# Selective-scan layer on eight Trainium2 cores: the product with C and its first halving add go from VectorE to GpSimd

## The chip, the cores and the metric

The kernel runs on all 8 cores of one Trainium2 chip. Each core computes one of the 8 sequences of the batch, with its own copy of the weights, and the cores exchange nothing. The metric is the device time in microseconds of the slowest core. Two runs of the kernel before took 8146.05 and 8429.04 us (median 8287.54).

## The reference, cut to what matters

Per sequence (L = 2048 tokens, D = 1024, inner width 2048, 16 states) a Mamba-like layer is followed by a mixture of experts:

```python
xz = einsum('bld,de->ble', layernorm(x), in_proj_w)
x_, z = split(xz, 2)
x_ = silu(causal_conv4(x_) + conv_b)
bcd = einsum('ble,ep->blp', x_, x_proj_w)
Bm, C = bcd[..., :16], bcd[..., 16:32]
dt = softplus(bcd[..., -1:] * dt_w + dt_b)
dA = exp(dt[..., None] * -exp(A_log))
dBx = (dt * x_)[..., None] * Bm[:, :, None, :]
# over time, per channel d and state n
h_t = dA_t * h + dBx_t
y_t = einsum('bdn,bn->bd', h_t, C_t)
y = (y + x_ * D) * silu(z)
x = x + layernorm(einsum('ble,ed->bld', y, out_proj_w))
x = x + layernorm(moe(layernorm(x)))   # 15 experts and a shared one
```

The change concerns only the part from `dBx` to `y`, and the buffers around it.

## The kernel before, in words

The program is one straight sequence per engine, written out by hand: each `block.vector`, `block.scalar`, `block.tensor`, `block.sync` or `block.gpsimd` function appends instructions to that engine's stream, and counters (`c_t` for TensorE, `c_s` ScalarE, `c_v` VectorE, `d_gp` and `d_sy` for DMAs) order the streams. Nothing is scheduled by a tool, so an instruction that waits holds everything behind it on its engine.

First the weights are cast to bf16 and written to scratch in HBM. Then the 2048 tokens are worked through in 8 chunks of 256 (`c`), and after every second chunk the scan runs over a superchunk of 512 tokens (`sc_i`, 4 of them). Channels lie in 16 groups of 128 partitions (`NG`, index `g_`).

Per chunk: GpSimd issues the DMAs of x into `xc` (L344, cast to bf16 on the way). ScalarE (`f_ln1sq`) copies `xc` to `m_xbf` (L356) and squares it into `m_xsq` (L357), eight tiles of 128x256 each, and TensorE sums both over partitions (L285, L289) for the first layernorm. Input projection (L415), convolution (L468 to L479, VectorE), silu (L495) and the small projection (L509) follow.

Per superchunk: ScalarE copies B and C, repeated over 128 partitions, into `brep` and `crep` (L571, L597; 16 x 512 f16 each). Then `f_dtda` on ScalarE makes `m_dtg` once per group and `m_da` once per state (L632, two buffers), and `f_scan` on VectorE does, for each group: `m_wdt` (L647); for each of 16 states `m_dbx` (L658) and the scan (L662) into `h_buf[:, n, :]`; the last column into `h_last` (L666); `h_buf *= crep` over all 16x512 elements (L668); four halving adds (L670, L673, L676, L679); the skip term (L681) into `y_tmp`, f32; and the gate (L686) into `y_g`. Every step waits for the one before it. `h_buf` is single, so the next group's first scan follows the last add.

TensorE takes `y_g` of each group as it comes (L736, first half of the output projection); the second half runs after the last group, with weights by DMA (L719). The second layernorm and the residual (L796, L800, L803, with `y_tmp` as scratch) end the superchunk, and the x of the next two chunks is loaded only then. The mixture of experts runs after the fourth superchunk, in its own buffers; the change does not touch it.

Of the kernel before, what the change touches and what calls it, by code (L numbers as in the profile page):

```python
# [45 lines left out]
def build_program():  # L46
# [47 lines left out]
    with st:  # L94
# [3 lines left out]
        def sem(name):  # L98
            return Tok(st.enter_context(nc.semaphore(name)))
# [16 lines left out]
        k_d = sb("k_d", (128, NG))  # L116
# [20 lines left out]
        block = st.enter_context(nc.Block())  # L137
        tk = {}
# [96 lines left out]
        with ms:  # L235
            def msb(name, shape, dt=F32):
                return ms.enter_context(nc.sbuf_tensor(name, list(shape), dt))

            xc = msb("xc", (128, 2, ND, TC), BF16)
            m_xbf = msb("m_xbf", (128, ND, TC), BF16)  # L240
            m_xsq = msb("m_xsq", (128, ND, TC), BF16)
            m_xln = msb("m_xln", (128, ND, TC), BF16)
            w_kt = msb("w_kt", (128, 2, 512), BF16)
# [88 lines left out]
            for c in range(NCH):  # L332
                sc_i = c // 2
# [28 lines left out]
                ln_emit("ln1", c, [m_xbf[:, k, :] for k in range(ND)],  # L362
                        [m_xsq[:, k, :] for k in range(ND)], D,
                        (c_s, tk[("sq", "ln1", c)]))
                stat_free = (c_t, tk[("stat", "ln1", c)])
# [15 lines left out]
                for mg in range(8):  # L381
# [217 lines left out]
                rep_free = (c_s, tk[("crep", sc_i, NS - 1)])  # L599

                _sb = c_v.n
                for g_ in range(NG):
                    tk[("wdt", sc_i, g_)] = _sb + 41 * g_ + 1
                    for n in range(NS):
                        tk[("dbx", sc_i, g_ * NS + n)] = _sb + 41 * g_ + 2 + 2 * n
                        tk[("scan", sc_i, g_ * NS + n)] = _sb + 41 * g_ + 3 + 2 * n
                    tk[("hcp", sc_i, g_)] = _sb + 41 * g_ + 34
                    tk[("yg", sc_i, g_)] = _sb + 41 * (g_ + 1)
                tk[("scandone", sc_i)] = _sb + 41 * NG
                tk[("ygdone", sc_i)] = _sb + 41 * NG  # L610
# [26 lines left out]
                def f_scan(v, sc_i=sc_i):  # L637
                    v.wait_ge(c_s.h, tk[("evac", 2 * sc_i + 1, 7)])
                    v.wait_ge(c_s.h, tk[("siludone", 2 * sc_i + 1)])
                    if sc_i >= 1:  # L640
                        v.wait_ge(c_t.h, tk[("uproj", sc_i - 1)])
                    for g_ in range(NG):
                        v.wait_ge(c_s.h, tk[("dt", sc_i, g_)])
                        if g_ >= 1:
                            v.wait_ge(c_v.h, tk[("yg", sc_i, g_ - 1)])
                        assert tk[("wdt", sc_i, g_)] == c_v.inc(
                            v.tensor_mul(m_wdt[:], m_dtg[:], x_post[:, g_, :]))  # L647
                        if g_ == 0:
# [23 lines left out]
                        v.wait_ge(c_v.h, t1)  # L672
                        t1 = c_v.inc(v.tensor_add(h_buf[:, 0:4, :], h_buf[:, 0:4, :],  # L673
                                                  h_buf[:, 4:8, :]))
                        v.wait_ge(c_v.h, t1)
                        t1 = c_v.inc(v.tensor_add(h_buf[:, 0:2, :], h_buf[:, 0:2, :],  # L676
                                                  h_buf[:, 2:4, :]))
                        v.wait_ge(c_v.h, t1)
                        t1 = c_v.inc(v.tensor_add(h_buf[:, 0, :], h_buf[:, 0, :], h_buf[:, 1, :]))  # L679
                        v.wait_ge(c_v.h, t1)  # L680
                        t1 = c_v.inc(v.scalar_tensor_tensor(y_tmp[:], x_post[:, g_, :],  # L681
                                                            k_d[:, g_:g_ + 1],
                                                            h_buf[:, 0, :], AL.mult, AL.add))
                        v.wait_ge(c_v.h, t1)
                        assert tk[("yg", sc_i, g_)] == c_v.inc(
                            v.tensor_mul(y_g[:, g_, :], y_tmp[:], z_s[:, g_, :]))  # L686
                    assert tk[("scandone", sc_i)] == c_v.n
# [650 lines left out]
```

## Time and profile before

| what | value |
|---|---|
| device time of the profiled execution | 8140.04 us |
| its span, slowest core | 8138.4 us |
| spans of the eight cores | 8111.6 to 8138.4 us |
| median of two runs | 8287.54 us (8146.05 and 8429.04) |
| busy, of the span | DVE 46%, PE 36%, ACT 25%, POOL 2% |

The profile is of one execution, on the slowest core. DVE is VectorE, ACT ScalarE, PE TensorE, POOL GpSimd. Busy shares are averages over stages that have different limits; a stage is read by itself, in a window.

### The profile page before, as it was taken

The numbers are of one execution on the slowest core, as the hardware profiler recorded it, in microseconds if no ns is written. First come the engines' busy times: TensorE is split into PE (matmuls) and PEld (weight loads), VectorE is DVE, ScalarE is ACT, GpSimd is POOL, SyncE is SP. The second block draws the span as 40 slices with busy tenths as digits, with TensorE's granted clock in tenths as the row PEclk, the third lists the DMA queues.
The fourth block names the chain that finished last, engine by engine and source line by source line (L and its number), as shares of the span: only waits on it lengthen the run. The fifth ranks groups of instructions, "written<-read, shape, count | busy, mean of one in ns | idle before, by whom it ended". The sixth has DMA issues, their size and how long they took to land.

```text
span 8138.4 us, 45922 instructions; the slowest of 8 cores (8111.6 to 8138.4 us)
## 1 busy us (share of the span) xinstructions
PE 2958.0 (36%) x11908; PEld 1238.2 (15%) x11908; DVE 3719.2 (46%) x5093; ACT 2030.5 (25%) x2980; POOL 180.3 (2%) x348
## 2 busy tenths in 40 slices
PE   0331001331001331001331001157777777777774
PEld 0110000110000110000110000023333323332331
DVE  0026886226886226996227886322222222222224
ACT  2123332123232123222123222321222122222222
POOL 0000000000000000000000000000000000000000
PEclk9955555555555555555555555578888888888886
DMA  5210000110000110000110000011211121112101
GB/s 158 80 42 2 3 3 13 47 42 2 3 3 13 47 42 2 4 3 13 47 42 2 3 4 11 11 42 48 77 42 42 51 74 42 42 42 76 49 31 42
DMA packets 162337, 272.44 MB, mean 33 GB/s; under 512 B 19311, under 2 KB 121968, under 8 KB 161025
## 3 DMA queue, kind: packets, MB, share of 16 engines
q0 software_dynamic: 49536, 163.60, 5.9%
q1 hardware_dynamic: 112546, 105.92, 4.3%
q8 instruction: 102, 1.67, 0.1%
q14 instruction: 153, 1.25, 0.0%
HBM read 252.67 MB, written 20.97 MB: 34 GB/s over the span
## 4 chain that ended last, share of the span: by engine, by line
DVE 41%; PE 29%; DMA 11%; ACT 9%; issue 7%; DVEq 1%; POOL 1%; SPq 1%; ACTq 0%; POOLq 0%
DVE h_buf L662 16%; PE p_w L1173 13%; PE p_h L1099 8%; DVE m_dbx L658 5%; DMA w_kt<-scr_in 5%; PE p_proj L415 4%; DVE h_buf L668 3%; DMA f_stage<-e_w 3%; DVE conv_acc L473 2%; DVE f_wb L1072 2%; DVE h_buf L670 2%; DVE f_he L1145 2%; DVE h_buf L673 1%; POOL f_stage L1060 1%; DMA cast_stage<-w_out 1%
## 5 line engine op out<-in xcount | busy, mean ns | idle before, releaser
L632 ACT ACTIVATE m_da<-m_dtg,k_a 128x512 f16<-128x512 f16 x1024 | 738.4, 721 | 1848.2 <-DVE h_buf L662 1838.9
L736 PE MATMUL p_proj<-y_g,w_kt 128*128 128x512 bf16 x512 | 191.6, 517 | 2681.6 <-DVE y_g L686 2630.8
L1173 PE MATMUL p_w<-f_he,f_wb 128*128 128x512 bf16 x4096 | 1028.9, 415 | 366.6 <-DVE f_he L1145 356.9
L1099 PE MATMUL p_h<-f_xln,f_wb 128*128 128x512 bf16 x4096 | 940.5, 390 | 268.5 <-DVE f_wb L1072 243.5
L662 DVE TENSOR_TENSOR_SCAN h_buf<-m_da,h_last,m_dbx 128x512 f16<-128x512 f16 x768 | 985.4, 1283 | 83.2 <-DVE m_dbx L658 4.1
L415 PE MATMUL p_proj<-m_xln,w_kt 128*128 128x256 bf16 x2048 | 488.9, 410 | 485.6 <-DMA w_kt<-scr_in 262.1
L1205 DVE TENSOR_TENSOR f_acc<-p_w,f_acc 128x512 bf16<-128x512 f32 x480 | 332.1, 692 | 706.8 <-PE p_w L1173 647.5
L1173 PEld LDWEIGHTS p_w<-f_he,f_wb 128*128 128x128 bf16 x4096 | 420.9, 105 | 946.9 <-issue 562.9
L1099 PEld LDWEIGHTS p_h<-f_xln,f_wb 128*128 128x128 bf16 x4096 | 404.1, 100 | 796.1 <-issue 353.1
L1115 ACT ACT_TABLE_LOAD x64 | 82.1, 1283 | 1633.2 <-PE p_h L1099 1633.2
L658 DVE TENSOR_TENSOR m_dbx<-m_wdt,brep 128x512 f16<-128x512 f16 x1024 | 435.4, 425 | 111.7 <-DVE h_buf L662 3.2
L736 PEld LDWEIGHTS p_proj<-y_g,w_kt 128*128 128x128 bf16 x512 | 50.2, 115 | 2822.9 <-issue 2810.1
L1145 DVE TENSOR_TENSOR f_he<-f_he,f_cwrep 128x4096 bf16<-128x4096 bf16 x60 | 137.5, 2291 | 740.4 <-ACT f_cwrep L1137 740.4
L468 DVE TENSOR_SCALAR conv_acc<-x_pre,k_conv_w 128x256 f32<-128x256 bf16 x128 | 44.5, 347 | 906.2 <-ACT x_pre L440 470.3
L1115 ACT ACTIVATE f_he<-p_h,k_eb 128x512 bf16<-128x512 f32 x480 | 324.8, 687 | 406.1 <-PE p_h L1099 405.4
L1072 DVE CAST f_wb<-f_stage 128x1024 bf16<-128x1024 f32 x256 | 159.8, 688 | 442.4 <-DMA f_stage<-e_w 395.8
L415 PEld LDWEIGHTS p_proj<-m_xln,w_kt 128*128 128x128 bf16 x2048 | 237.0, 131 | 739.4 <-issue 665.1
L662 DVE TENSOR_TENSOR_SCAN h_buf<-m_da,m_dbx 128x512 f16<-128x512 f16 x256 | 313.7, 1225 | 26.4
L668 DVE TENSOR_TENSOR h_buf<-h_buf,crep 128x8192 f16<-128x8192 f16 x64 | 283.2, 4425 | 6.7
L296 DVE TENSOR_SCALAR rowa<-p_st 1x256 f32<-1x256 f32 x16 | 6.6, 412 | 564.3 <-PE p_st L289 564.3
L473 DVE SCALAR_TENSOR_TENSOR conv_acc<-x_pre,k_conv_w,conv_acc 128x253 f32<-128x253 bf16 (+2 forms) x384 | 185.4, 483 | 41.5 <-DVE conv_acc L479 1.2
L1060 POOL DMA_DIRECT2D f_stage<-e_w x240 | 125.1, 528 | 2330.7 <-DVE f_wb L1072 2311.9
(144 smaller groups left out, 2279.1 us busy)
## 6 DMA issues: line engine op xcount, KB each, us to landing
f_stage<-e_w POOLq DMA_DIRECT2D x240, 512.0 KB, 5.2
w_kt<-scr_in SPq DMA_DIRECT2D x512, 128.0 KB, 2.0
cast_stage<-w_in POOLq DMA_DIRECT2D x8, 2048.0 KB, 10.8
w_kt<-scr_out SPq DMA_DIRECT2D x128, 128.0 KB, 2.0
scr_in<-cast_bf SPq DMA_DIRECT2D x64, 128.0 KB
cast_stage<-w_out POOLq DMA_DIRECT2D x16, 512.0 KB, 4.5
f_stage<-s_w POOLq DMA_DIRECT2D x16, 512.0 KB, 5.8
out<-f_out SPq DMA_DIRECT2D x32, 256.0 KB, 2.2
```

The lines of the kernel that those rows point to most:

```text
L415: inst = t.matmul(p_proj[:, j * 512:j * 512 + TC], w_kt[:, wpar, j * 128:(j + 1) * 128], m_xln[:, k, :], start=(k == 0), stop=(k == 7))
L473: t1 = c_v.inc(v.scalar_tensor_tensor(conv_acc[:, cp, off:TC], x_pre[:, g_, 0:TC - off], k_conv_w[:, g_, kk:kk + 1], conv_acc[:, cp, off:T ...
L632: s.activation(m_da[:, dpar, :], m_dtg[:], ACT.Exp, scale=k_a[:, g_, n:n + 1]))
L658: v.tensor_mul(m_dbx[:], m_wdt[:], brep[:, n, :]))
L662: v.tensor_tensor_scan(h_buf[:, n, :], m_da[:, dpar, :], m_dbx[:], init, AL.mult, AL.add))
L668: t1 = c_v.inc(v.tensor_mul(h_buf[:], h_buf[:], crep[:]))
L1072: c_v.inc(v.tensor_copy(f_wb[:, slot, hh * 4 + j, :], f_stage[:, j, :]))
L1099: inst = t.matmul(p_h[:, j * TF:(j + 1) * TF], f_wb[:, s1, k, (hmg * 2 + j) * 128:(hmg * 2 + j + 1) * 128], f_xln2[:, k, ts:ts + TF], star ...
L1115: s.activation(f_he[:, hp, m, :], p_h[:, j * TF:(j + 1) * TF], ACT.Relu, bias=b1[:, m:m + 1]))
L1145: v.tensor_mul(f_he[:, hp], f_he[:, hp], bcast))
L1173: inst = t.matmul(p_w2[:, j * TF:(j + 1) * TF], f_wb[:, s2, k, (dmg * 2 + j) * 128:(dmg * 2 + j + 1) * 128], f_he[:, hp, k, :], start=(k = ...
L1205: tok = c_v.inc(v.tensor_add(f_acc[:, m, ts:ts + TF], p_w2[:, j * TF:(j + 1) * TF], f_acc[:, m, ts:ts + TF]))
```

## The change

The product with `crep` and the first halving add leave `f_scan` and become a function of their own on GpSimd, `f_gps`, with a counter `c_g`. `h_buf` has two halves, used in turn by even and odd groups; the remaining adds, skip term and gate of group g-1 (`fin`) follow the scans of group g. `m_xbf` goes (TensorE reads `xc` itself), `y_g` becomes another name for `z_s`, and `y_tmp` is f16. Two waits move: `z_s` waits for the output projection instead of for the gate, and the wait for `crep` goes from VectorE to GpSimd.

```diff
-            m_xbf = msb("m_xbf", (128, ND, TC), BF16)
+            y_g = z_s
-            h_buf = msb("h_buf", (128, NS, SC), F16)
+            h_buf = msb("h_buf", (128, 2, NS, SC), F16)
-            y_tmp = msb("y_tmp", (128, SC))
-            y_g = msb("y_g", (128, NG, SC), BF16)
+            y_tmp = msb("y_tmp", (128, SC), F16)
...
-                        c_s.inc(s.copy(m_xbf[:, dtile, :], xc[:, par, dtile, :]))
...
-                                s.wait_ge(c_v.h, tk[("ygdone", sc_i - 1)])
+                                s.wait_ge(c_t.h, tk[("uproj", sc_i - 1)])
...
+                    def fin(gg):
+                        gp = gg % 2
+                        v.wait_ge(c_g.h, tk[("gps", sc_i, gg)])
+                        t1 = c_v.inc(v.tensor_add(h_buf[:, gp, 0:4, :], h_buf[:, gp, 0:4, :],
+                                                  h_buf[:, gp, 4:8, :]))
...
+                            v.tensor_mul(y_g[:, gg, :], y_tmp[:], z_s[:, gg, :]))
...
-                            v.tensor_copy(h_last[:, g_, :], h_buf[:, :, SC - 1]))
-                        v.wait_ge(c_v.h, tk[("hcp", sc_i, g_)])
-                        t1 = c_v.inc(v.tensor_mul(h_buf[:], h_buf[:], crep[:]))
-                        v.wait_ge(c_v.h, t1)
-                        t1 = c_v.inc(v.tensor_add(h_buf[:, 0:8, :], h_buf[:, 0:8, :],
-                                                  h_buf[:, 8:16, :]))
...
+                            v.tensor_copy(h_last[:, g_, :], h_buf[:, gpar, :, SC - 1]))
+                        if g_ >= 1:
+                            fin(g_ - 1)
+                    fin(NG - 1)
...
+                def f_gps(g, sc_i=sc_i):
+                    g.wait_ge(c_s.h, tk[("crep", sc_i, NS - 1)])
+                    for g_ in range(NG):
+                        gpar = g_ % 2
+                        g.wait_ge(c_v.h, tk[("hcp", sc_i, g_)])
+                        t1 = c_g.inc(g.tensor_mul(h_buf[:, gpar], h_buf[:, gpar], crep[:]))
+                        g.wait_ge(c_g.h, t1)
+                        assert tk[("gps", sc_i, g_)] == c_g.inc(
+                            g.tensor_add(h_buf[:, gpar, 0:8, :], h_buf[:, gpar, 0:8, :],
+                                         h_buf[:, gpar, 8:16, :]))
+                block.gpsimd(f_gps)
```

VectorE's stream at the end of a group, before: the last scan, the column copy, then product, four adds, skip term, gate, and the next group's `m_wdt`. (A scan is listed here under the name SCALAR_TENSOR_TENSOR.)

```order
265 L662 SCALAR_TENSOR_TENSOR h_buf<-m_da,m_dbx 128x512
266 L666 COPY h_last<-h_buf 128x16
267 L668 TENSOR_TENSOR h_buf<-h_buf,crep 128x8192
268 L670 TENSOR_TENSOR h_buf<-h_buf 128x4096
269 L673 TENSOR_TENSOR h_buf<-h_buf 128x2048
270 L676 TENSOR_TENSOR h_buf<-h_buf 128x1024
271 L679 TENSOR_TENSOR h_buf<-h_buf 128x512
272 L681 SCALAR_TENSOR_TENSOR y_tmp<-x_post,k_d,h_buf 128x512
273 L686 TENSOR_TENSOR y_g<-y_tmp,z_s 128x512
274 L647 TENSOR_TENSOR m_wdt<-m_dtg,x_post 128x512
```

The same place in the changed kernel, at the end of the second group; its last five operations before `m_wdt` belong to the first group.

```order
299 L693 SCALAR_TENSOR_TENSOR h_buf<-m_da,m_dbx 128x512
300 L697 COPY h_last<-h_buf 128x16
301 L657 TENSOR_TENSOR h_buf<-h_buf 128x2048
302 L661 TENSOR_TENSOR h_buf<-h_buf 128x1024
303 L664 TENSOR_TENSOR h_buf<-h_buf 128x512
304 L667 SCALAR_TENSOR_TENSOR y_tmp<-x_post,k_d,h_buf 128x512
305 L672 TENSOR_TENSOR z_s<-y_tmp,z_s 128x512
306 L680 TENSOR_TENSOR m_wdt<-m_dtg,x_post 128x512
```

The rows of 8192 and 4096 elements have left VectorE. GpSimd's stream in the changed kernel, around the first superchunk's scan (before, the loads of x stood there with nothing between them):

```order
13 L347 DMA xc<-x 128x256 x7
14 L714 UNCONDITIONAL_BRANCH
15 L709 TENSOR_TENSOR h_buf<-h_buf,crep 128x8192 [waits c_s,c_v]
16 L712 TENSOR_TENSOR h_buf<-h_buf 128x4096 [waits c_g]
17 L709 TENSOR_TENSOR h_buf<-h_buf,crep 128x8192 [waits c_v]
18 L712 TENSOR_TENSOR h_buf<-h_buf 128x4096 [waits c_g]
```

Sixteen such pairs stand there per superchunk, ahead of the next loads of x.

## Rows read from the trace of the kernel before

**Rows 1.** The page: busy time, then DVE, POOL and TensorE clock in 40 slices
```profile
PE 2958.0 (36%) x11908; PEld 1238.2 (15%) x11908; DVE 3719.2 (46%) x5093; ACT 2030.5 (25%) x2980; POOL 180.3 (2%) x348
...
DVE  0026886226886226996227886322222222222224
...
POOL 0000000000000000000000000000000000000000
PEclk9955555555555555555555555578888888888886
```

**Rows 2.** The page: the chain that ended last, by engine and line
```profile
DVE 41%; PE 29%; DMA 11%; ACT 9%; issue 7%; DVEq 1%; POOL 1%; SPq 1%; ACTq 0%; POOLq 0%
DVE h_buf L662 16%; PE p_w L1173 13%; PE p_h L1099 8%; DVE m_dbx L658 5%; DMA w_kt<-scr_in 5%; PE p_proj L415 4%; DVE h_buf L668 3%; DMA f_stage<-e_w 3%; DVE conv_acc L473 2%; DVE f_wb L1072 2%; DVE h_buf L670 2%; DVE f_he L1145 2%; DVE h_buf L673 1%; POOL f_stage L1060 1%; DMA cast_stage<-w_out 1%
```

**Rows 3.** Busy time by stage: a scan stage, then the experts
```profile
1885.00:2573.00 688.00, 28.51 (x62) 6.82 (x63) 614.97 (x656) 204.05 (x287) 0.00 (x0) 0.50 0.01 3
...
5090.00:8138.00 3048.00, 2084.12 (x8636) 866.29 (x8636) 812.38 (x1196) 678.34 (x888) 133.44 (x256) 0.83 0.13 47
```

**Rows 4.** Groups of VectorE instructions in that scan stage, busy us, mean ns
```profile
L662 DVE TENSOR_TENSOR_SCAN h_buf<-m_da,h_last,m_dbx 128x512 f16<-128x512 f16 x256 | 328.5, 1283 | 28.1 <-DVE m_dbx L658 1.8
L658 DVE TENSOR_TENSOR m_dbx<-m_wdt,brep 128x512 f16<-128x512 f16 x256 | 108.8, 425 | 28.6 <-DVE h_buf L662 1.4 <-ACT m_da L632 0.5 <-DVE m_wdt L647 0.5
L668 DVE TENSOR_TENSOR h_buf<-h_buf,crep 128x8192 f16<-128x8192 f16 x16 | 70.8, 4425 | 1.7
L670 DVE TENSOR_TENSOR h_buf<-h_buf 128x4096 f16<-128x4096 f16 x16 | 36.7, 2292 | 1.7
...
L686 DVE TENSOR_TENSOR y_g<-y_tmp,z_s 128x512 bf16<-128x512 f32 x16 | 11.1, 692 | 1.7
...
L647 DVE TENSOR_TENSOR m_wdt<-m_dtg,x_post 128x512 f16<-128x512 f16 x16 | 6.8, 425 | 58.5 <-ACT m_dtg L622 56.9
```

**Rows 5.** VectorE in order of time, end of a group: start us, length us
```profile
2518.14 4.42 DVE L668 TENSOR_TENSOR h_buf<-h_buf,crep 128x8192 f16<-128x8192 f16 x1
2522.67 2.29 DVE L670 TENSOR_TENSOR h_buf<-h_buf 128x4096 f16<-128x4096 f16 x1
2525.07 1.23 DVE L673 TENSOR_TENSOR h_buf<-h_buf 128x2048 f16<-128x2048 f16 x1
...
2528.58 0.69 DVE L686 TENSOR_TENSOR y_g<-y_tmp,z_s 128x512 bf16<-128x512 f32 x1
2529.37 0.43 DVE L647 TENSOR_TENSOR m_wdt<-m_dtg,x_post 128x512 f16<-128x512 f16 x1
```

**Rows 6.** All engines in order of time: the product of two following groups
```profile
1917.01 4.42 DVE L668 TENSOR_TENSOR h_buf<-h_buf,crep 128x8192 f16<-128x8192 f16 x1
...
1956.23 0.76 ACT L617 ACTIVATE m_spt<-p_dtr,k_dtb,k_dtw 128x512 f16<-128x512 f32 x1
1957.08 0.63 ACT L622 ACTIVATE m_dtg<-m_spt 128x512 f16<-128x512 f16 x1
...
1959.72 4.43 DVE L668 TENSOR_TENSOR h_buf<-h_buf,crep 128x8192 f16<-128x8192 f16 x1
```

**Rows 7.** ACT in order of time: squares alone, then copies and squares
```profile
1392.82 2.56 ACT L777 ACTIVATE m_xsq<-m_u 128x256 bf16<-128x256 bf16 x8
...
1450.54 0.40 ACT L356 COPY m_xbf<-xc 128x256 bf16<-128x256 bf16 x1
...
1455.13 0.41 ACT L357 ACTIVATE m_xsq<-xc 128x256 bf16<-128x256 bf16 x1
```

**Rows 8.** Groups of VectorE instructions, whole program
```profile
L803 DVE TENSOR_TENSOR x<-xc,y_tmp 128x256 bf16<-128x256 bf16 x64 | 27.2, 425 | 7.4 <-DVE y_tmp L800 0.9
```

**Rows 9.** GpSimd's issues of the expert weights: count, duration ns min/median/max
```profile
L1060 POOL DMA_DIRECT2D f_stage<-e_w x240: 527/527/537, 5401.1 to 7847.0; - x120
```

More of the change, by code:

```diff
@@ L105, in build_program @@
         c_v = sem("c_v")
+        c_g = sem("c_g")
         c_o0 = sem("c_o0")
@@ L274, in build_program @@
             stat_free = None
+            for _sc in range(NSC):
+                for _g in range(NG):
+                    tk[("gps", _sc, _g)] = 32 * _sc + 2 * (_g + 1)
             def ln_emit(tag, idx, srcs_bf, srcs_sq, dim, sq_tok):
@@ L360, in build_program @@
                 block.scalar(f_ln1sq)
-                ln_emit("ln1", c, [m_xbf[:, k, :] for k in range(ND)],
+                ln_emit("ln1", c, [xc[:, par, k, :] for k in range(ND)],
                         [m_xsq[:, k, :] for k in range(ND)], D,
@@ L601, in build_program, with _fin_seq @@
                 _sb = c_v.n
+                _seq = []
+                def _fin_seq(gg):
+                    _seq.extend([("t2", gg), ("t3", gg), ("t4", gg),
+                                 ("stt", gg), ("yg", gg)])
                 for g_ in range(NG):
-                    tk[("wdt", sc_i, g_)] = _sb + 41 * g_ + 1
+                    _seq.append(("wdt", g_))
                     for n in range(NS):
[L605 to L610, printed above, removed]
+                        _seq.append(("dbx", g_ * NS + n))
+                        _seq.append(("scan", g_ * NS + n))
+                    _seq.append(("hcp", g_))
+                    if g_ >= 1:
+                        _fin_seq(g_ - 1)
+                _fin_seq(NG - 1)
+                for _i, (_nm, _id) in enumerate(_seq):
+                    tk[(_nm, sc_i, _id)] = _sb + _i + 1
+                tk[("scandone", sc_i)] = tk[("hcp", sc_i, NG - 1)]
+                tk[("ygdone", sc_i)] = tk[("yg", sc_i, NG - 1)]
                 def f_dtda(s, sc_i=sc_i):
@@ L641, in f_scan @@
                         v.wait_ge(c_t.h, tk[("uproj", sc_i - 1)])
+                    def fin(gg):
[3 more added lines that the diff above has]
+                                                  h_buf[:, gp, 4:8, :]))
+                        assert t1 == tk[("t2", sc_i, gg)]
+                        v.wait_ge(c_v.h, t1)
+                        t1 = c_v.inc(v.tensor_add(h_buf[:, gp, 0:2, :], h_buf[:, gp, 0:2, :],
+                                                  h_buf[:, gp, 2:4, :]))
+                        v.wait_ge(c_v.h, t1)
+                        t1 = c_v.inc(v.tensor_add(h_buf[:, gp, 0, :], h_buf[:, gp, 0, :],
+                                                  h_buf[:, gp, 1, :]))
+                        v.wait_ge(c_v.h, t1)
+                        t1 = c_v.inc(v.scalar_tensor_tensor(y_tmp[:], x_post[:, gg, :],
+                                                            k_d[:, gg:gg + 1],
+                                                            h_buf[:, gp, 0, :], AL.mult, AL.add))
+                        v.wait_ge(c_v.h, t1)
+                        assert tk[("yg", sc_i, gg)] == c_v.inc(
+                            v.tensor_mul(y_g[:, gg, :], y_tmp[:], z_s[:, gg, :]))
                     for g_ in range(NG):
+                        gpar = g_ % 2
                         v.wait_ge(c_s.h, tk[("dt", sc_i, g_)])
-                        if g_ >= 1:
-                            v.wait_ge(c_v.h, tk[("yg", sc_i, g_ - 1)])
+                        if g_ == 0:
+                            v.wait_ge(c_s.h, tk[("brep", sc_i, NS - 1)])
                         assert tk[("wdt", sc_i, g_)] == c_v.inc(
                             v.tensor_mul(m_wdt[:], m_dtg[:], x_post[:, g_, :]))
-                        if g_ == 0:
-                            v.wait_ge(c_s.h, tk[("crep", sc_i, NS - 1)])
                         for n in range(NS):
@@ L661, in f_scan @@
                             assert tk[("scan", sc_i, i)] == c_v.inc(
-                                v.tensor_tensor_scan(h_buf[:, n, :], m_da[:, dpar, :],
+                                v.tensor_tensor_scan(h_buf[:, gpar, n, :], m_da[:, dpar, :],
                                                      m_dbx[:], init, AL.mult, AL.add))
@@ L665, in f_scan @@
                         assert tk[("hcp", sc_i, g_)] == c_v.inc(
-                            v.tensor_copy(h_last[:, g_, :], h_buf[:, :, SC - 1]))
-                        v.wait_ge(c_v.h, tk[("hcp", sc_i, g_)])
-                        t1 = c_v.inc(v.tensor_mul(h_buf[:], h_buf[:], crep[:]))
-                        v.wait_ge(c_v.h, t1)
-                        t1 = c_v.inc(v.tensor_add(h_buf[:, 0:8, :], h_buf[:, 0:8, :],
-                                                  h_buf[:, 8:16, :]))
-                        v.wait_ge(c_v.h, t1)
@@ L673, in f_scan @@
[L673 to L686, printed above, removed]
@@ L687, in f_scan @@
-                    assert tk[("scandone", sc_i)] == c_v.n
-                block.vector(f_scan)
+                            v.tensor_copy(h_last[:, g_, :], h_buf[:, gpar, :, SC - 1]))
+                        if g_ >= 1:
+                            fin(g_ - 1)
+                    fin(NG - 1)
+                    assert tk[("ygdone", sc_i)] == c_v.n
+                block.vector(f_scan)
+                def f_gps(g, sc_i=sc_i):
+                    g.wait_ge(c_s.h, tk[("crep", sc_i, NS - 1)])
+                    for g_ in range(NG):
+                        gpar = g_ % 2
+                        g.wait_ge(c_v.h, tk[("hcp", sc_i, g_)])
[4 more added lines that the diff above has]
+                                         h_buf[:, gpar, 8:16, :]))
```

## Prediction

> **What bounds the kernel now.** I read the page first. The forty slices [rows 1] show four repeats of a tall block of DVE (8 and 9 tenths) with a low stretch between them, and then the experts, where DVE is at 2. POOL shows 0 tenths throughout. The chain of waits gives DVE 41% of the span, and the lines of the scan lead it: L662, L658, L668, L670 [rows 2]. The table by stage settles it: in a scan stage of 688 us DVE is busy 615 us, ACT 204 us, PE 29 us and POOL not at all [rows 3]. The missing 73 us of DVE are gaps of about 0.1 us between instructions that wait for each other. So in the four scan stages (about 2.7 of 8.1 ms) VectorE's own sequence is the time: one microsecond off it is one microsecond off the kernel, and one microsecond of VectorE held up is one added. From one group's product to the next is 1959.72 - 1917.01 = 42.7 us [rows 6], 64 times in all.
>
> **What leaves VectorE.** By starts, the product takes 2522.67 - 2518.14 = 4.53 us and the first add 2525.07 - 2522.67 = 2.40 us [rows 5], 6.93 us per group, 64 x 6.93 = 443 us. The gate L686 reads f32 `y_tmp` and takes 692 ns; with `y_tmp` in f16 it has the form of L647, two 16-bit inputs of mixed kind at 425 ns [rows 4]: 0.267 us x 64 = 17 us. Together 460 us, 7.2 us per group, and VectorE's own sequence would be 42.7 - 7.2 = 35.5 us per group. The remaining three adds, skip and gate still stand on it, only one group later. ACT does not become late: it makes the next group's `m_dtg` at 1957.08 while VectorE still does the last scan of this one [rows 6], and after the change it has the five operations of `fin`, from 2525.07 to 2529.37 less the gate's gain, 4.0 us [rows 5], to run in. That is less cover than today's 11 us, and enough, as `m_dtg` is ready before the last scan ends.
>
> **What leaves ScalarE and the tail.** Eight copies and eight squares run from 1450.54 to 1455.54, 5.00 us; eight squares alone take 2.56 us [rows 7]. TensorE's sums wait for them, and nothing else runs there, so 2.4 us x 8 chunks = 20 us go. L803 gets 16-bit inputs only. The fast form costs (4425 - 425) / (8192 - 512) = 0.521 ns per element and 158 ns fixed [rows 4], so 0.29 us for 256 elements instead of 425 ns [rows 8]: 0.13 x 64 = 8 us. L796 and L800 read PSUM and stay. Together 28 us.
>
> **The moved waits** cost nothing in my sum. `z_s` is written by ScalarE after it has evacuated the projection in its own stream, so the new wait is already met there. The wait for `crep` left VectorE, but `m_dtg`, which VectorE needs first, is behind the `crep` copies in ScalarE's stream. The next loads of x now stand behind GpSimd's 32 operations, but they wait for the end of the superchunk anyway, which waits for `fin`. Upper bound of all this: the 57 us of idle before the first L647 of a stage [rows 4] stay.
>
> **What arrives on GpSimd.** No row shows it computing. Its pair handles 8192 + 4096 elements per partition. From below, at the fastest rate of such rows, it costs what VectorE needs, 4.43 + 2.29 = 6.7 us [rows 4]. From above, the slowest rate at which any long row here combines two f16 inputs is the scan, 1283 ns for 512 elements, 2.51 ns per element: 12288 x 2.51 = 30.8 us. I take the scan's rate with the fixed part of 158 ns removed, (1283 - 158) / 512 = 2.2 ns per element: 18.2 us for the product and 9.2 us for the add, P = 27.3 us per group (an estimate). I go near the upper row because VectorE's fast rate is a special form of its own: with one f32 input L686 already takes 692 ns where L647 takes 425 ns [rows 4], and no row shows that GpSimd has such a form. The Trainium skill (GPSIMD Engine Reference, section "Elementwise — side-by-side cycle accounting") has 4497 ns for a two-input add of 2048 f32 elements; by it the pair would cost 27.0 us, and the sum would be the same within 20 us; no row here shows it.
>
> **Beside or instead.** Now the question is whether these 27.3 us lie beside VectorE's work. If they do, they are hidden: 27.3 is less than 35.5. If the two engines can't both read SBUF, they are added. Every operation of VectorE in the stage but the 128x16 column copy reads two SBUF tensors, as do both of GpSimd's. The trace has no row that shows two such operations at once: POOL is 0.00 in the scan stage [rows 3]. The only POOL work beside a busy VectorE are DMA issues, steady at 527 to 537 ns over 240 of them [rows 9], which read no tile, so they exclude neither answer. The two ends are therefore nothing taken from VectorE and all 27.3 us taken per group.
>
> The Trainium skill speaks against this change: in SBUF — State Buffer, section "Who interferes with whom", it says that a VectorE instruction with two SBUF inputs contends with a GpSimd instruction that reads SBUF, and that the one that started first keeps the interface for its whole length. By that rule all of it is added; no row here shows it. By the rows alone either end is open, and I take the end where all is added as the likeliest, because both of GpSimd's operations and nearly every one of VectorE's in this stage draw on SBUF twice.
>
> The sum then, from the profiled execution's 8140 us: + 64 x 27.3 = + 1747; - 460; - 28: **9399, say 9400 us**. One group takes 35.5 + 27.3 = 62.8 us instead of 42.7. Who waits for whom does not matter: if VectorE's scans are held while GpSimd works, or GpSimd until VectorE pauses at `fin`, the two times add. The profiled execution lies at the lower of the two runs shown (8146 us); their median of 8288 holds one much longer run, and against that median the change would be + 13%.
>
> **Rivals.** (1) *Side by side* (the side opposite to my forecast). GpSimd works under the next group's scans and takes nothing. Then 460 + 28 us go, and only the last pair of each superchunk is exposed: VectorE has `fin` of group 14 (4.0 us) to do and then waits 27.3 - 4.0 = 23.3 us, four times, 93 us. 8140 - 488 + 93 = 7745 us. For it: POOL idle in these stages, and a cover of 35.5 us for 27.3. The point from which it decides: (8140 - 7745) / 64 = 6.2 us per group may be taken from VectorE before the gain is gone, so at least 21 us of each pair must be hidden. (2) *Stretched*: VectorE is slowed while GpSimd works, but both get on. Half of the pair's time taken gives the middle, (7745 + 9399) / 2 = 8572 us; between a quarter and three quarters it is 8160 to 8990. The rows speak neither for nor against it; it needs an interface that is shared piece by piece. (3) *GpSimd is the bound*: side by side, but its pair takes more than 35.5 us, 2.9 ns per element, slower than the scan row. At 45 us per pair a group takes 45 instead of 42.7, and each superchunk ends one VectorE group (35.5 us) later: 8140 + 64 x 2.3 + 4 x 35.5 - 28 = 8401 us.
>
> **How the numbers follow.** Added in full 0.64, side by side 0.18, stretched 0.14, GpSimd the bound 0.04. A measurement of this kernel tells about 2% from no change, 163 us, so the limits are 7977 and 8303. Side by side is faster (0.18), a sliver of the stretched case too: faster 0.19. Within 2% are the weakest stretched cases and GpSimd at some 43 us: 0.05. Slower 0.76. The range leaves out the side-by-side case (0.18) and reaches down to 8150, the lower end of the stretched one. Its upper end is the scan's whole rate, 8140 + 64 x 30.8 - 488 = 9623, and some way beyond, 9950, where a pair costs 35.9 us, since nothing in the rows caps GpSimd. The likeliest case's own range is 9150 to 9900.
>
> **What would show it.** Added in full: in a scan stage, single rows of VectorE's scan or `m_dbx` of some 18 and 9 us, or gaps of that length, once each per group; starts of one group to the next 60 to 66 us apart; a scan stage of 1000 us instead of 688. Side by side: the scan at 1283 ns throughout, groups 35.5 us apart, an idle of 23 us before the last `fin`. The gate at 425 ns, the copies to `m_xbf` gone and the residual's add at 0.29 us hold in every case. The forecast is wrong if scans keep 1283 ns while POOL is busy; its size is wrong if POOL's pair is far from 27 us.

## The result, and the profile after

The changed kernel takes 9089.56 us (median of 11 runs; the kernel before, beside it, 8162.2 us). In some executions of either kernel the cores of one die, or of both, take some per cent longer at a lower granted clock, and every ratio here compares the executions without that. The ratio is 1.1162, 95% interval 1.1116 to 1.1209: 11.6% slower, where 9400 us were forecast against the profiled 8140, 15.5% slower. The profiled execution of the changed kernel took 9094.77 us, with a span of 9093.2 us.

The page of the changed kernel, busy time and four of the lines over 40 slices, to be read against [rows 1]:

```profile
PE 2983.3 (33%) x11908; PEld 1241.2 (14%) x11908; DVE 4710.1 (52%) x4965; ACT 2011.1 (22%) x2916; POOL 1754.3 (19%) x476
...
DVE  0119999126999524999722899943222222222224
...
POOL 0004444002444201444300344410000000000000
PEclk9955555555555555555555555555988888888877
```

DVE has fewer instructions than before (4965 against 5093) and is busy 991 us longer. A plain offload would show the opposite. The blocks of the scan stages have gone from 8 and 6 tenths to 9, and POOL's 4 tenths lie under them. The experts at the right have not changed.

The costliest groups of the changed kernel on both engines, whole program (columns: line, operation, operands, count | busy us, mean ns | idle before):

```profile
L693 DVE TENSOR_TENSOR_SCAN h_buf<-m_da,h_last,m_dbx 128x512 f16<-128x512 f16 x768 | 1007.8, 1312 | 82.5 <-DVE m_dbx L689 3.2
L661 DVE TENSOR_TENSOR h_buf<-h_buf 128x1024 f16<-128x1024 f16 x64 | 950.8, 14857 | 6.7
L689 DVE TENSOR_TENSOR m_dbx<-m_wdt,brep 128x512 f16<-128x512 f16 x1024 | 496.4, 485 | 111.8 <-DVE h_buf L693 3.2 <-ACT m_da L643 2.1 <-ACT m_dtg L633 0.5
L664 DVE TENSOR_TENSOR h_buf<-h_buf 128x512 f16<-128x512 f16 x64 | 470.7, 7355 | 6.7
...
L693 DVE TENSOR_TENSOR_SCAN h_buf<-m_da,m_dbx 128x512 f16<-128x512 f16 x256 | 321.2, 1255 | 27.1 <-DVE m_dbx L689 0.9
...
L657 DVE TENSOR_TENSOR h_buf<-h_buf 128x2048 f16<-128x2048 f16 x64 | 93.8, 1465 | 0.3 <-issue 0.3
...
L672 DVE TENSOR_TENSOR z_s<-y_tmp,z_s 128x512 bf16<-128x512 f16 x64 | 27.2, 425 | 7.0 <-DVE y_tmp L667 0.5
```

```profile
L709 POOL TENSOR_TENSOR h_buf<-h_buf,crep 128x8192 f16<-128x8192 f16 x64 | 1051.4, 16428 | 3791.1 <-DVE h_last L697 3791.1
L712 POOL TENSOR_TENSOR h_buf<-h_buf 128x4096 f16<-128x4096 f16 x64 | 522.2, 8160 | 9.2
```

The same two adds in the kernel before, whole program:

```profile
L676 DVE TENSOR_TENSOR h_buf<-h_buf 128x1024 f16<-128x1024 f16 x64 | 44.3, 692 | 7.0 <-DVE h_buf L673 0.5
...
L679 DVE TENSOR_TENSOR h_buf<-h_buf 128x512 f16<-128x512 f16 x64 | 27.2, 425 | 6.6
```

An add of 1024 elements (L661) has a mean of 14.9 us; its twin L676 before took 0.69 us. An add of 512 (L664) has 7.4 us instead of 0.42. Nothing is reported as waiting: the idle in front of each group is 6.7 us over all 64 instructions. That is the trap of this profile: being held by the other engine is written into the *length* of an instruction, as busy time, not as idle with a releaser, so the list of waits says nothing of it.

VectorE and GpSimd of the changed kernel in order of time (start, length):

```profile
2207.24 0.18 DVE L697 COPY h_last<-h_buf 128x16 f16<-128x16 f16 x1
2207.34 1.23 DVE L657 TENSOR_TENSOR h_buf<-h_buf 128x2048 f16<-128x2048 f16 x1
2207.56 16.50 POOL L709 TENSOR_TENSOR h_buf<-h_buf,crep 128x8192 f16<-128x8192 f16 x1 [30.61 <-DVE h_last L697]
2208.67 15.93 DVE L661 TENSOR_TENSOR h_buf<-h_buf 128x1024 f16<-128x1024 f16 x1
2224.20 8.17 POOL L712 TENSOR_TENSOR h_buf<-h_buf 128x4096 f16<-128x4096 f16 x1
2224.71 7.94 DVE L664 TENSOR_TENSOR h_buf<-h_buf 128x512 f16<-128x512 f16 x1
2232.75 0.75 DVE L667 SCALAR_TENSOR_TENSOR y_tmp<-x_post,k_d,h_buf 128x512 f16<-128x512 bf16 x1
...
2265.47 16.50 POOL L709 TENSOR_TENSOR h_buf<-h_buf,crep 128x8192 f16<-128x8192 f16 x1 [33.10 <-DVE h_last L697]
```

The column copy releases GpSimd. VectorE's first add is already running and keeps its length; GpSimd's product has its row from 2207.56 to 2224.06, and L661, an add that takes 0.69 us alone, ends half a microsecond later, at 2224.60. GpSimd waits too: this product has 16.50 us, and 15.65 us in e7 below, where nothing holds it; the 0.85 us between them is about the part of L657 that it meets. The same repeats with GpSimd's add (to 2232.37) and L664 (to 2232.65). So the two engines take turns, one long instruction at a time. A group is 2265.47 - 2207.56 = 57.9 us (before 42.7 [rows 6], forecast 62.8), and the scan stage, from VectorE's first operation to the end of its last at 3050.1, 929 us (before 688 [rows 3]); the window below has 10 us more, in which VectorE is idle:

```profile
2121.00:3060.00 939.00, 33.29 (x72) 7.97 (x72) 864.88 (x624) 207.55 (x292) 393.27 (x32) 0.50 0.01 3
```

**The account.** VectorE is held by the sum over lines of busy time now less that of the same work before: L661 906.5, L664 443.5, L689 61.0, L693 29.9, L657 15.4, together 1456 us, 22.8 us per group. A second count agrees: VectorE is busy 4710.1 us here and 3253.3 us in e3 below, with the same 4965 instructions and none of them held, 1456.8 us less. Then 8140 - 443 - 17 - 28 + 1456 = 9108 us against the measured 9095.

### The profile page after: what moved, and what is told of

Read it like the earlier page. It is cut to its first block, busy times and chain, and to the rows that moved or that the text cites. A ratio compares the mean times of both kernels' runs of the same rounds, so it can differ in the third digit from the quotient of the medians.

```text
span 9093.2 us, 45802 instructions; the slowest of 8 cores (9069.0 to 9093.2 us)
## 1 busy us (share of the span) xinstructions
PE 2983.3 (33%) x11908; PEld 1241.2 (14%) x11908; DVE 4710.1 (52%) x4965; ACT 2011.1 (22%) x2916; POOL 1754.3 (19%) x476
## 4 chain that ended last, share of the span: by engine, by line
DVE 47%; PE 27%; DMA 9%; ACT 8%; issue 6%; DVEq 1%; POOL 1%; SPq 0%; ACTq 0%; POOLq 0%
DVE h_buf L693 15%; PE p_w L1199 11%; DVE h_buf L661 10%; PE p_h L1125 8%; DVE m_dbx L689 6%; DVE h_buf L664 5%; DMA w_kt<-scr_in 4%; PE p_proj L417 4%; DMA f_stage<-e_w 2%; DVE conv_acc L475 2%; DVE f_wb L1098 2%; DVE f_he L1171 2%; DVE h_buf L657 1%; DMA cast_stage<-w_out 1%; ACT L1163 1%
## 5 line engine op out<-in xcount | busy, mean ns | idle before, releaser
L709 POOL TENSOR_TENSOR h_buf<-h_buf,crep 128x8192 f16<-128x8192 f16 x64 | 1051.4, 16428 | 3791.1 <-DVE h_last L697 3791.1
L762 PE MATMUL p_proj<-z_s,w_kt 128*128 128x512 bf16 x512 | 191.5, 516 | 3656.3 <-DVE z_s L672 3603.7
L693 DVE TENSOR_TENSOR_SCAN h_buf<-m_da,h_last,m_dbx 128x512 f16<-128x512 f16 x768 | 1007.8, 1312 | 82.5 <-DVE m_dbx L689 3.2
L661 DVE TENSOR_TENSOR h_buf<-h_buf 128x1024 f16<-128x1024 f16 x64 | 950.8, 14857 | 6.7
L762 PEld LDWEIGHTS p_proj<-z_s,w_kt 128*128 128x128 bf16 x512 | 50.0, 114 | 3797.7 <-issue 3784.6
L689 DVE TENSOR_TENSOR m_dbx<-m_wdt,brep 128x512 f16<-128x512 f16 x1024 | 496.4, 485 | 111.8 <-DVE h_buf L693 3.2
L712 POOL TENSOR_TENSOR h_buf<-h_buf 128x4096 f16<-128x4096 f16 x64 | 522.2, 8160 | 9.2
L664 DVE TENSOR_TENSOR h_buf<-h_buf 128x512 f16<-128x512 f16 x64 | 470.7, 7355 | 6.7
L1141 ACT ACT_TABLE_LOAD x64 | 82.1, 1283 | 1628.6 <-PE p_h L1125 1628.6
## 6 DMA issues: line engine op xcount, KB each, us to landing
cast_stage<-w_in POOLq DMA_DIRECT2D x8, 2048.0 KB, 10.6
```

Source lines behind the costliest of these rows:

```text
L661: t1 = c_v.inc(v.tensor_add(h_buf[:, gp, 0:2, :], h_buf[:, gp, 0:2, :], h_buf[:, gp, 2:4, :]))
L664: t1 = c_v.inc(v.tensor_add(h_buf[:, gp, 0, :], h_buf[:, gp, 0, :], h_buf[:, gp, 1, :]))
L693: v.tensor_tensor_scan(h_buf[:, gpar, n, :], m_da[:, dpar, :], m_dbx[:], init, AL.mult, AL.add))
L709: t1 = c_g.inc(g.tensor_mul(h_buf[:, gpar], h_buf[:, gpar], crep[:]))
L712: g.tensor_add(h_buf[:, gpar, 0:8, :], h_buf[:, gpar, 0:8, :], h_buf[:, gpar, 8:16, :]))
L1141: s.activation(f_he[:, hp, m, :], p_h[:, j * TF:(j + 1) * TF], ACT.Relu, bias=b1[:, m:m + 1]))
```

## The experiments

The theory: a VectorE instruction with two SBUF inputs and a GpSimd instruction that reads SBUF exclude each other, so the times add. The rivals: the rest of the change costs (late order, two halves); any GpSimd work or its semaphores hold VectorE; only the long operations do; a fixed cost per hand-over.

### e1_defer and e2_small: the change without GpSimd, and the small edits alone

In e1 the changed kernel's late finish does the two operations itself:

```diff
                     def fin(gg):
                         gp = gg % 2
-                        v.wait_ge(c_g.h, tk[("gps", sc_i, gg)])
...
+                        t1 = c_v.inc(v.tensor_mul(h_buf[:, gp], h_buf[:, gp], crep[:]))
+                        v.wait_ge(c_v.h, t1)
+                        t1 = c_v.inc(v.tensor_add(h_buf[:, gp, 0:8, :], h_buf[:, gp, 0:8, :],
+                                                  h_buf[:, gp, 8:16, :]))
...
-                block.gpsimd(f_gps)
```

> Everything of the change but the engine: two halves of h_buf, finishing one group late, y_g in z_s, f16 y_tmp, no m_xbf; product and first add are VectorE's again, at the head of the late finish. Theory (the loss is VectorE held by GpSimd): the rest of the change is worth what the prediction gave it, 17 + 28 = 45 us, so 8095 us, ratio 0.994, and no VectorE row is longer than before. Rival (the late order or the two halves cost): slower than before.

e2 puts only these, and the first layernorm's reading of `xc` itself, into the kernel before:

```diff
-            m_xbf = msb("m_xbf", (128, ND, TC), BF16)
...
+            y_g = z_s
...
-            y_tmp = msb("y_tmp", (128, SC))
-            y_g = msb("y_g", (128, NG, SC), BF16)
+            y_tmp = msb("y_tmp", (128, SC), F16)
...
-                        c_s.inc(s.copy(m_xbf[:, dtile, :], xc[:, par, dtile, :]))
...
-                                s.wait_ge(c_v.h, tk[("ygdone", sc_i - 1)])
+                                s.wait_ge(c_t.h, tk[("uproj", sc_i - 1)])
```

> The kernel before with only the small edits (y_g in z_s, f16 y_tmp, no m_xbf, the z_s wait). Both theories: 8140 - 45 = 8095 us, ratio 0.994: gate at 425 ns, residual add at 292 ns, eight copies gone per chunk. If it differs from the run with the late order, the difference is the order's own cost.

Measured: e1 ratio 0.9952 (0.9853 to 1.005), lowest run 8076.42 us; e2 ratio 0.9927 (0.9901 to 0.9953), lowest 8085.79 us. Both fit the 45 us of the prediction (ratio 0.994), and both lie within 2% of the kernel before. Groups of VectorE in e1, whole program:

```profile
L658 DVE TENSOR_TENSOR h_buf<-h_buf,crep 128x8192 f16<-128x8192 f16 x64 | 283.2, 4425 | 6.9 <-DVE h_last L703 1.2
L660 DVE TENSOR_TENSOR h_buf<-h_buf 128x4096 f16<-128x4096 f16 x64 | 146.7, 2292 | 6.7
...
L667 DVE TENSOR_TENSOR h_buf<-h_buf 128x1024 f16<-128x1024 f16 x64 | 44.3, 692 | 6.7
L670 DVE TENSOR_TENSOR h_buf<-h_buf 128x512 f16<-128x512 f16 x64 | 27.2, 425 | 7.0 <-DVE h_buf L667 0.5
```

Same order, same halves, these rows at their old length. So the loss comes with the move to GpSimd. That the late order is free is known only to e1's interval, some 40 us to either side.

### e3_write and e4_copy: GpSimd writes only, or reads one input

```diff
-                        t1 = c_g.inc(g.tensor_mul(h_buf[:, gpar], h_buf[:, gpar], crep[:]))
+                        c_p.n += 1
+                        g.memset(h_buf[:, gpar], 0.0).then_inc(c_p.h, 1)
+                        g.wait_ge(c_p.h, c_p.n)
+                        t1 = c_g.inc(g.memset(h_buf[:, gpar], 0.0))
...
-                            g.tensor_add(h_buf[:, gpar, 0:8, :], h_buf[:, gpar, 0:8, :],
-                                         h_buf[:, gpar, 8:16, :]))
+                            g.memset(h_buf[:, gpar, 0:8, :], 0.0))
```

> GpSimd's two operations become three fills with zero of the same places (8192, 8192 and 4096 elements): it writes and reads nothing. Left out: the product with C and the first add. Theory (both engines must READ SBUF to collide): VectorE's scans stay at 1.28 us and its adds at 0.69 and 0.42 us while GpSimd is busy; with fills of F us in all the time is 8140 - 488 + 4 x (F - 4), 7650 to 7750 us. Rival (any GpSimd work, or its semaphores, holds VectorE): VectorE rows as long as the fills again.

Measured: 7691.73 us median, profiled 7683.72, ratio 0.9438 (0.9415 to 0.946). e3 in order of time:

```profile
1833.89 6.93 POOL L711 MEMSET h_buf<- 128x8192 f16 x1 [14.06 <-DVE h_last L698]
1835.03 0.69 DVE L662 TENSOR_TENSOR h_buf<-h_buf 128x1024 f16<-128x1024 f16 x1
1835.82 0.42 DVE L665 TENSOR_TENSOR h_buf<-h_buf 128x512 f16<-128x512 f16 x1
1840.93 6.92 POOL L713 MEMSET h_buf<- 128x8192 f16 x1
1847.98 3.51 POOL L716 MEMSET h_buf<- 128x4096 f16 x1
```

This kernel leaves out the product with C and the first add. GpSimd works 17.4 us per group, behind the same waits and one more, and VectorE's two adds run inside it at full speed. The rival "any GpSimd work or its semaphores" falls. With F = 17.4 the expectation gives 8140 - 488 + 4 x 13.4 = 7706 us. This is also the side-by-side case, seen with fills in place of the real work.

In e4 the two operations are copies out of `crep`; the product with C and the first add are left out here too:

```diff
-                        t1 = c_g.inc(g.tensor_mul(h_buf[:, gpar], h_buf[:, gpar], crep[:]))
+                        t1 = c_g.inc(g.tensor_copy(h_buf[:, gpar], crep[:]))
...
+                            g.tensor_copy(h_buf[:, gpar, 0:8, :], crep[:, 8:16, :]))
```

> GpSimd's two operations become copies with one SBUF input (8192 and 4096 elements out of crep). Left out: the product with C and the first add. Theory (GpSimd's reading of SBUF is enough): VectorE is still held for each copy's whole length, once per copy and group, and the time is 8140 - 488 + 64 x (length of both copies, less about 1 us). Rival (only two-input operations of GpSimd collide): VectorE rows at their own length, about 7700 us.

Measured: two runs, 8252.63 us (profiled) and 8384.41 us. e4 in order of time:

```profile
2210.38 7.60 POOL L709 COPY h_buf<-crep 128x8192 f16<-128x8192 f16 x1 [33.37 <-DVE h_last L697]
2211.21 7.31 DVE L661 TENSOR_TENSOR h_buf<-h_buf 128x1024 f16<-128x1024 f16 x1
2218.11 3.87 POOL L712 COPY h_buf<-crep 128x4096 f16<-128x4096 f16 x1
2218.62 3.63 DVE L664 TENSOR_TENSOR h_buf<-h_buf 128x512 f16<-128x512 f16 x1
```

One input is enough: the adds are held for nearly each copy's length. Summed as above VectorE is held 9.8 us per group for copies of 11.7 us in all; 8140 - 488 + 64 x 9.8 = 8279 us, 26 us over the measured. e3 and e4 differ in whether GpSimd reads, and that decides.

### e5_order: other VectorE instructions beside GpSimd

```diff
+                        if g_ >= 1:
+                            fin(g_ - 1)
+                        if g_ < NG - 1:
+                            v.wait_ge(c_s.h, tk[("dt", sc_i, g_ + 1)])
+                            assert tk[("wdt", sc_i, g_ + 1)] == c_v.inc(
+                                v.tensor_mul(m_wdt[:], m_dtg[:], x_post[:, g_ + 1, :]))
                         assert tk[("hcp", sc_i, g_)] == c_v.inc(
                             v.tensor_copy(h_last[:, g_, :], h_buf[:, gpar, :, SC - 1]))
-                        if g_ >= 1:
-                            fin(g_ - 1)
```

> Late finish and the next group's m_wdt moved ahead of the column copy that releases GpSimd, so that m_dbx and the first scan of the next group meet GpSimd's operations instead of the two adds. Theory (times add, whoever is held): the same as the changed kernel within 1%, ratio 1.11 to 1.12 to before; the long rows move from the adds (15.9 and 7.9 us) to one m_dbx and one scan per group. Rival (the adds in place on the same h_buf are what collides): the long rows vanish and the time falls towards 7750 us.

Measured: 9097.04 us, ratio 1.1147 (1.1107 to 1.1187), the same as the changed kernel. e5 in order of time:

```profile
2150.41 0.43 DVE L691 TENSOR_TENSOR m_dbx<-m_wdt,brep 128x512 f16<-128x512 f16 x1
2150.54 15.78 POOL L715 TENSOR_TENSOR h_buf<-h_buf,crep 128x8192 f16<-128x8192 f16 x1 [458.60 <-ACT m_da L645]
2150.94 16.46 DVE L695 TENSOR_TENSOR_SCAN h_buf<-m_da,h_last,m_dbx 128x512 f16<-128x512 f16 x1
```

Now a scan is 16.46 us long, on the other half of `h_buf`, while the add of 1024 elements is back at 692 ns. It doesn't matter which of these instructions meets GpSimd or whether they touch the same half; the sum stays.

### e6_split: short GpSimd instructions

```diff
-                        t1 = c_g.inc(g.tensor_mul(h_buf[:, gpar], h_buf[:, gpar], crep[:]))
+                        for n in range(NS):
+                            g.tensor_mul(h_buf[:, gpar, n, :], h_buf[:, gpar, n, :],
+                                         crep[:, n, :]).then_inc(c_p.h, 1)
+                            c_p.n += 1
...
+                        for n in range(7):
+                            g.tensor_add(h_buf[:, gpar, n, :], h_buf[:, gpar, n, :],
+                                         h_buf[:, gpar, n + 8, :]).then_inc(c_p.h, 1)
+                            c_p.n += 1
...
+                        t1 = c_g.inc(g.tensor_add(h_buf[:, gpar, 7, :], h_buf[:, gpar, 7, :],
+                                                  h_buf[:, gpar, 15, :]))
```

> GpSimd's product in 16 pieces of 512 elements and its add in 8, nothing else changed. Theory (the interface is held for one instruction): no VectorE row is held for 16 us, but some 24 rows per group by about 1 us each, and the total is no better than the changed kernel, ratio 1.10 to 1.15. Rival (the long hold is the trouble, short ones interleave): the time falls well below, towards 8570 us or less.

Measured: 8781.65 us, ratio 1.076 (1.072 to 1.0799), below the expected 1.10. e6, VectorE in order of time, then its GpSimd group:

```profile
2192.45 1.12 DVE L690 TENSOR_TENSOR m_dbx<-m_wdt,brep 128x512 f16<-128x512 f16 x1
2193.68 1.98 DVE L694 TENSOR_TENSOR_SCAN h_buf<-m_da,h_last,m_dbx 128x512 f16<-128x512 f16 x1
2195.76 1.12 DVE L690 TENSOR_TENSOR m_dbx<-m_wdt,brep 128x512 f16<-128x512 f16 x1
2196.99 1.98 DVE L694 TENSOR_TENSOR_SCAN h_buf<-m_da,h_last,m_dbx 128x512 f16<-128x512 f16 x1
...
L711 POOL TENSOR_TENSOR h_buf<-h_buf,crep 128x512 f16<-128x512 f16 x1024 | 1613.1, 1610 | 2614.2 <-DVE h_last L698 2614.2
```

The pattern is as expected, turns in which each of these VectorE rows is 0.70 us longer (0.42 to 1.12, 1.28 to 1.98). The size was not: 24 pieces hold VectorE 16.4 us per group (busy 4304.1 us against e3's 3253.3, over 64), not 22.8. A piece's own row, 1.6 us, includes its waiting for VectorE: the shortest row of a piece is 1.14 us. So 0.70 of 1.14 us holds VectorE, and 0.44 us does not; whether that lies at the start or at the end these rows don't say. The pieces also last longer, so that VectorE is idle 90 us in all at the ends of the superchunks: 8140 - 488 + 1051 + 90 = 8793 us against the profiled 8766.55. The pieces still lose; the stretched rival (a quarter to three quarters taken) is what they come nearest to.

### e7_psum and e10_psum_last: VectorE with one SBUF input

On top of e5:

```diff
-            m_wdt = msb("m_wdt", (128, SC), F16)
...
-            m_dbx = msb("m_dbx", (128, SC), F16)
...
+            m_wdt = p_st
+            m_dbx = p_rep2
```

> The order of e5, with m_wdt and m_dbx in PSUM (f32), so that m_dbx and the scan have one SBUF input each and nothing of VectorE with two stands beside GpSimd. Theory (VectorE's second SBUF input is what collides): scans at about 1.28 us and m_dbx at its f32 rate, about 0.69 us, while GpSimd is busy; a group is 35.5 + 16 x 0.27 = 39.8 us, the last pair of each superchunk is exposed in full: 8140 - 64 x 2.9 - 28 + 4 x 24 = 8022 us. Rival (the engines collide whatever VectorE reads): 9089 + 64 x 4.3 = 9360 us.

Measured: 8060.54 us median (lowest 8012.94), ratio 0.9852 (0.9789 to 0.9915), where the same order with SBUF operands (e5) had 1.1147. Against the kernel before it is 1.5% faster, by an interval that reaches from 0.8 to 2.1%. Groups of e7, VectorE and GpSimd (`m_dbx` is now written `p_rep`, `m_wdt` `p_st`):

```profile
L696 DVE TENSOR_TENSOR_SCAN h_buf<-m_da,h_last,p_rep 128x512 f16<-128x512 f16 x768 | 983.0, 1280 | 82.5 <-DVE p_rep L692 3.2
L692 DVE TENSOR_TENSOR p_rep<-p_st,brep 128x512 f32<-128x512 f32 x1024 | 716.8, 700 | 105.9 <-DVE h_buf L696 3.2 <-DVE p_st L683 1.0 <-ACT m_dtg L636 0.5
...
L716 POOL TENSOR_TENSOR h_buf<-h_buf,crep 128x8192 f16<-128x8192 f16 x64 | 1001.5, 15648 | 2788.4 <-DVE h_last L706 2326.6 <-ACT m_da L646 461.7
L719 POOL TENSOR_TENSOR h_buf<-h_buf 128x4096 f16<-128x4096 f16 x64 | 506.5, 7915 | 9.2
```

The scan has 1280 ns in the mean of 768 beside a busy GpSimd, and no row of either group is held. `m_dbx` pays for f32 (425 to 700 ns). GpSimd's own undisturbed time is seen here too: 15.65 + 7.92 = 23.6 us. One thing stays open: e7 changes two things about the operand at once, its place (SBUF to PSUM) and its type (f16 to f32). The scan's own length is the same with either (1283 and 1280 ns), but no run holds two SBUF inputs, one of them f32, against GpSimd, so that the place alone decides is argued, not shown.

For the last group of each superchunk e10 gives the two operations back to VectorE (`for g_ in range(NG - 1)` in `f_gps`, and the product and first add in `fin` when `gg == NG - 1`).

> e7 with the last group's product and first add of each superchunk on VectorE. Theory: what e7 still leaves exposed is the last GpSimd pair of each superchunk (23.6 us by e7's rows); on VectorE it is 6.9 us, so 4 x 16.7 = 67 us less than e7's 8013 to 8062 us, about 7950 to 7990 us. Rival (the wait at the end of a superchunk is for something else): no change.

Measured: 7959.85 us median (lowest 7943.45), ratio 0.9789 (0.9726 to 0.9853). Against e7's lowest run 69 us less, as expected. It beats both kernels, the one before by 2.1% (1.5 to 2.7%).

### e8_addonly: only the add

```diff
+                        assert tk[("prod", sc_i, g_)] == c_v.inc(
+                            v.tensor_mul(h_buf[:, gpar], h_buf[:, gpar], crep[:]))
...
-                        g.wait_ge(c_v.h, tk[("hcp", sc_i, g_)])
-                        t1 = c_g.inc(g.tensor_mul(h_buf[:, gpar], h_buf[:, gpar], crep[:]))
-                        g.wait_ge(c_g.h, t1)
+                        g.wait_ge(c_v.h, tk[("prod", sc_i, g_)])
```

> The product stays on VectorE, only the first add is GpSimd's. Theory: per group VectorE loses 2.4 us of add and 0.27 of gate, and is held 8.2 us less about 0.9 us: + 4.6 us x 64 - 28 = 8407 us. Rival (a fixed cost per hand-over rather than per length): nearer to half of the change's loss, 8600 us.

Measured: two runs, 8420.07 us (profiled, 8407 expected) and 8596.31 us. One row of VectorE is held per group, in most groups an add that takes 0.69 us alone (L662, 8.21 us in the group at 2029 us). One of the two GpSimd operations is left, the one of half the length, and it costs 7.5 us of holding per group, about a third of 22.8. The cost goes by length, not by hand-over.

### e9_pe_sum: the offload to TensorE

```diff
+                        def t_sum(gg):
+                            p_y = (p_st, p_rep2)[gg % 2]
+                            t.wait_ge(c_v.h, tk[("prod", sc_i, gg)])
+                            for n in range(NS):
+                                inst = t.matmul(p_y[:], k_eye_h[:], h_buf[:, gg % 2, n, :],
+                                                start=(n == 0), stop=(n == NS - 1))
+                            c_p.inc(inst)
...
                         t1 = c_v.inc(v.scalar_tensor_tensor(y_tmp[:], x_post[:, gg, :],
                                                             k_d[:, gg:gg + 1],
-                                                            h_buf[:, gp, 0, :], AL.mult, AL.add))
+                                                            p_y[:], AL.mult, AL.add))
```

> The sum over the 16 states goes to TensorE instead of GpSimd: the product stays on VectorE (4.53 us), then 16 accumulating matmuls of 128x512 with an identity into a free PSUM bank, and VectorE's skip term reads that bank one group later. Theory (what makes an offload pay is that the other engine doesn't meet VectorE at SBUF): per group VectorE loses the four adds and the gate's 0.27, 2.40 + 1.33 + 0.79 + 0.53 + 0.27 = 5.3 us, TensorE needs 16 x 0.43 = 6.9 us beside 37 us of VectorE, and only the last group's are exposed: 8140 - 341 - 28 + 4 x 6 = 7795 us, ratio 0.957, with every VectorE row at its own length. Rival (any engine's reading of h_buf holds VectorE): + 64 x 6.9, about 8230 us.

Measured: ratio 0.9569 (0.9501 to 0.9637), lowest 7772.57 us, median 7861.67. Groups of e9:

```profile
L685 DVE TENSOR_TENSOR_SCAN h_buf<-m_da,h_last,m_dbx 128x512 f16<-128x512 f16 x768 | 985.5, 1283 | 81.8 <-DVE m_dbx L681 2.3
...
L659 DVE SCALAR_TENSOR_TENSOR y_tmp<-x_post,k_d,p_rep 128x512 f16<-128x512 bf16 x32 | 23.7, 742 | 19.0 <-PE p_rep L744 19.0
...
L744 PE MATMUL p_rep<-h_buf,k_eye_h 128*128 128x512 f16 x512 | 183.8, 538 | 970.2 <-DVE h_buf L692 970.2
```

TensorE reads `h_buf` (the half of the group that is finished) while the scans of the next group run, and they keep a mean of 1283 ns over all 768. The only new wait is 19.0 us in all, at the ends of the superchunks. The granted clock was higher, 0.684 against 0.660 before, but that is not the gain: from the last update of x to the end, the experts take 3053 us against 3049 before, and the input projection (L416) is busy 489.9 us against 488.9. Similar idea (finish one group late on an idle engine), other engine and another share of the work, as the product stays on VectorE and all four adds go: 4.3% faster than before instead of 11.6% slower.

## Why the prediction was right, and its size too large

**What bounds the kernel** held: in every run the time moved with VectorE's sequence in the scan stages and what is exposed at their ends.

**What leaves** held: product and first add are gone, the gate is 425 ns, the residual's add 292 ns, and the 45 us of small edits fit what e2 measures alone.

**Moved waits at nothing** held. In the changed kernel GpSimd's product waits for VectorE's column copy all 64 times (3791.1 us, the whole idle of its row) and never for `crep`; after a superchunk's last pair GpSimd is idle for 91 us more before the next loads of x, which L829 releases; and ScalarE's `z_s` group has 0.4 us of idle. e1 has only the wait of `z_s`, as it has no GpSimd function.

**Beside or instead** was the step that decided, and the one that no row of before could show. It held: e4 and e5 show that the times add when VectorE has two SBUF inputs and GpSimd reads SBUF, e3 that they don't when GpSimd only writes, and e7 that they don't when one of VectorE's inputs is f32 in PSUM. The Trainium skill (SBUF — State Buffer, section "Who interferes with whom") states this, and the traces agree, down to who is held: in the changed kernel the running L657 finishes first, then GpSimd's product, then L661. That it is for the whole instruction, which the Trainium skill says too (the same page, section "SBUF: two separate sides"), is an upper bound here: 22.8 of 23.6 us in the changed kernel, and 0.70 of 1.14 us per piece in e6.

**P was mis-sized.** The forecast term was P = 27.3 us, from the scan's rate; GpSimd's rows sum to 16.43 + 8.16 = 24.6 us, of which 1.0 us is its own waiting for VectorE, and it needs 23.6 us undisturbed (e7), 15648 / 8192 = 1.9 ns per element instead of 2.2. That is (27.3 - 23.6) x 64 = 237 us of the miss. The estimate of 27.0 us from the Trainium skill's figure (GPSIMD Engine Reference, "Elementwise — side-by-side cycle accounting") was as far off: the figure is for f32, these rows are f16, and the measured 23.6 us decides.

**All 27.3 us added** was the second: 23.6 - 22.8 = 0.8 us per pair does not hold VectorE after all, 51 us. 9399 - 237 - 51 = 9111, and the account above gives 9108. Nothing else is open but some 15 us.

**The signs named beforehand** came out in kind, not in place and size. The prediction looked for long scans or `m_dbx` rows of 18 and 9 us, groups 60 to 66 us apart and a stage of 1000 us. Held were the remaining adds of `fin`, for 15.9 and 7.9 us, because `fin` stands directly behind the column copy that releases GpSimd; the groups lie 57.9 us apart and the stage takes 929 us. Only e5's order puts the long rows on scans.

Of the rivals, side by side (7745) is what e3 comes to (7684, with fills of 17.4 us instead of the work), stretched is nearest to e6, and GpSimd as the bound never occurred: its 23.6 us fit under 35.5.

## What to carry to other kernels

Before moving elementwise work from VectorE to GpSimd, look at what VectorE does meanwhile, not at whether GpSimd is idle: beside VectorE instructions with two SBUF inputs a GpSimd instruction that reads SBUF was added here, and at 3.5 times VectorE's price for f16 (15.65 us against 4.43 for the product). In this kernel the two ran side by side only when one operand of VectorE was f32 in PSUM or when GpSimd merely wrote, and even then the last pair of each superchunk was exposed. The sum over 16 slices cost next to nothing on TensorE. In a profile, look for VectorE rows far longer than their kind before looking for idle time.

## What was not expected of the hardware

- Holding is reported as busy time: VectorE's busy share rose from 46% to 52% while it did less.
- The hold is GpSimd's undisturbed length less about 0.4 us per instruction, in four kernels: 22.8 of 23.6 us for two instructions (changed kernel), 9.8 of 10.6 us for two (e4, its shortest copies 7.01 and 3.60 us), 7.5 of 7.9 us for one (e8), 0.70 of 1.14 us for a piece (e6). So 24 pieces held VectorE less in total than two long instructions (16.4 against 22.8 us per group), although their rows sum to about 38 us.
- One input is as bad as two in kind: GpSimd copies whose rows sum to 11.7 us held VectorE 9.8 us; fills of 17.4 us held it not at all.
